# A later load of the q, k, v weights and no products of zeros ahead of the first scores, in a one-layer language-model tower on eight cores

## What was changed

Two edits. The transfer of the q, k, v weights (and the biases behind it in SyncE's list) waits for the second gather. All the `fill` units between the first transposes (`E0.0`) and the first scores (`M0.0`), 43 products in 19 units, are taken from TensorE's list; four units (7 products) ahead of `E0.0` and all behind `M0.0` stay.

```diff
     "pe": (
-        "warm.0 fill23.0@1 fill4.0@2 fill8.0@3 fill17.0@1 E0.0@B fill5.0@1 fill10.0@2 fill13.0@3 fill18.0@1 fill6.0@3 "
-        "E1.0@C h0.0@A E2.0@B E3.0@A fill11.0@3 fill7.0@3 h1.0@A fill3.0@1 E0.1@B fill9.0@2 fill12.0@2 x0.0@A fill19.0@3 "
-        "E1.1@L fill1.0@2 v0.0@C E2.1@B x1.0@A fill26.0@3 fill27.0@3 R0.0@C E3.1@L I0.0@L fill28.0@3 E0.2@B fill29.0@2 "
-        "h0.1@C bias.0@A h1.1@A E1.2@C R1.0@B v1.0@A I1.0@L fill30.0@2 E3.2@B h0.2@C x0.1@A fill31.0@3 x1.1@L E2.2@B "
-        "fill32.0@1 M0.0@C M1.0@B M2.0@A h1.2@L M3.0@C M4.0@A fill25.0@1 M5.0@C fill21.0@3 M0.1@B T.0@C R0.1@A M1.1@C "
+        "warm.0 fill23.0@1 fill4.0@2 fill8.0@3 fill17.0@1 E0.0@B E1.0@C h0.0@A E2.0@B E3.0@A h1.0@A E0.1@B x0.0@A E1.1@L "
+        "v0.0@C E2.1@B x1.0@A R0.0@C E3.1@L I0.0@L E0.2@B h0.1@C bias.0@A h1.1@A E1.2@C R1.0@B v1.0@A I1.0@L E3.2@B h0.2@C "
+        "x0.1@A x1.1@L E2.2@B M0.0@C M1.0@B M2.0@A h1.2@L M3.0@C M4.0@A fill25.0@1 M5.0@C fill21.0@3 M0.1@B T.0@C R0.1@A "
...
             if item == "loadqkv":
+
+                sp.wait_ge(gathered[1], 16)
                 sp.dma_start(stage, w_qkv.rearrange("(k p) c -> p k c", p=P)).then_inc(qkv_in, 16)
                 sp.dma_start(bqk[:], b_qk).then_inc(qkv_in, 16)
```

## What the kernel has to compute

```python
# x: (32, 512) token ids; tables of 256, 64 and 16 columns; C = 256, 16 heads of 16
h = sum over i of where(lo_i <= x < hi_i, table_i[x - lo_i] @ w_i, 0)
n = layernorm(h)
q, k, v = heads(n @ wq.T + bq), heads(n @ wk.T + bk), heads(n @ wv.T + bv)
q, k = rope(q), rope(k)
h = h + (softmax(causal(q @ k.T / 4)) @ v) @ wp.T + bp
n = layernorm(h); prev = n shifted by one token
xr, xk = mu_r * n + (1 - mu_r) * prev, mu_k * n + (1 - mu_k) * prev
h = h + sigmoid(xr @ W_r.T) * (square(relu(xk @ W_k.T)) @ W_v.T)
```

## The kernel as it stood

| | before |
|---|---|
| median of 3 runs | 284.93 us (284.77 to 288.22) |
| profiled execution, own time | 287.64 us |
| its span (core 6, the slowest) | 285.8 us |
| spans of the 8 cores | 283.8, 280.5, 281.2, 282.9, 281.7, 283.3, 285.8, 282.2 us |
| mean granted clock of the 8 cores | 0.994, 0.999, 1.000, 0.994, 1.000, 0.984, 0.988, 0.999 |
| busy on core 6: PE, DVE, ACT, POOL | 262.7 (92%), 216.4 (76%), 167.5 (59%), 169.8 us (59%) |
| all products of zeros, L595 (67) | 20.3 us |

### One profiled run, no edit

One profiled execution on the slowest core, in us unless ns is written; L12 is line 12 of the kernel. 1 busy time (PEld: TensorE's weight loads), 2 busy tenths in 40 slices (PEclk: granted clock), 3 DMA queues, 4 the chain that ended last, 5 costly groups with the idle time before them and its releaser, 6 DMA issues.

```text
span 285.8 us, 6100 instructions; the slowest of 8 cores (280.5 to 285.8 us)
## 1 busy us (share of the span) xinstructions
PE 262.7 (92%) x2085; PEld 172.2 (60%) x2085; DVE 216.4 (76%) x547; ACT 167.5 (59%) x262; POOL 169.8 (59%) x211
## 2 busy tenths in 40 slices
PE   8589997999999999999999999999999999978992
PEld 3256675864744544746765856667557666447892
DVE  6306254799898799888899876998994996586955
ACT  1015515331669646586759867448888757843870
POOL 4216917892558928355867258775884585745521
PEclk9779999999999999999999999999999999999999
DMA  4582118123203523412410341443142102000004
GB/s 99 177 254 65 48 48 204 28 69 131 74 5 108 170 71 126 142 46 80 166 25 20 111 144 40 122 142 107 28 167 75 54 32 77 2 1 2 0 4 145
DMA packets 19668, 24.36 MB, mean 85 GB/s; under 512 B 6853, under 2 KB 11030, under 8 KB 19638
## 3 DMA queue, kind: packets, MB, share of 16 engines
q1 hardware_dynamic: 17910, 19.65, 23.2%
q0 software_dynamic: 768, 2.75, 3.3%
q10 hardware_dynamic: 960, 1.57, 1.9%
HBM read 7.18 MB, written 2.20 MB: 33 GB/s over the span
## 4 chain that ended last, share of the span: by engine, by line
PE 58%; DVE 16%; DMA 7%; POOL 6%; ACT 5%; issue 4%; SPq 2%; ACTq 0%; DVEq 0%; POOLq 0%
PE ps_pv L466 8%; PE ps_L L576 4%; PE ps_L L521 4%; PE ps_pv L595 4%; DVE ps_C L860 3%; PE ps_A L499 3%; PE ps_C L499 3%; DMA emb<-in_table,row_id 3%; DVE ps_B L860 3%; DMA inv_dram<-inv_sums 2%; PE ps_B L452 2%; PE ps_L L534 2%; PE ps_C L435 2%; PE ps_A L452 2%; DVE ps_A L860 2%
## 5 line engine op out<-in xcount | busy, mean ns | idle before, releaser
L1015 POOL TENSOR_SCALAR_AFFINE_SELECT probs<-probs 128x512 f32<-128x512 f32 x64 | 41.3, 654 | 42.7 <-ACT probs L654 35.6
L466 PE MATMUL ps_pv<-probs,vx 128*17 128x128 f32 (+3 forms) x512 | 43.2, 437 | 0.4 <-POOL probs L1015 0.2
L654 ACT ACTIVATE probs<-ps_A 128x1024 f32<-128x1024 f32 (+2 forms) x34 | 30.1, 884 | 8.2 <-PE ps_A L452 8.0
L860 DVE CUSTOM_DVE_ANT_0 ps_C<-ps_C,cst 128x512 f32<-128x512 f32 (+1 forms) x52 | 31.5, 645 | 4.3 <-PE ps_C L435 4.2
L654 ACT ACTIVATE probs<-ps_B 128x1024 f32<-128x1024 f32 (+2 forms) x33 | 29.3, 887 | 7.5 <-PE ps_B L452 6.7
L654 ACT ACTIVATE probs<-ps_C 128x1024 f32<-128x1024 f32 (+2 forms) x29 | 25.3, 871 | 10.7 <-PE ps_C L452 7.3
L860 DVE CUSTOM_DVE_ANT_0 ps_B<-ps_B,cst 128x512 f32<-128x512 f32 (+1 forms) x44 | 27.5, 664 | 1.5 <-PE ps_B L435 1.0
L1023 POOL DMA_INDIRECT emb<-in_table,row_id x16 | 16.3, 1017 | 18.1 <-PE ps_B L487 8.7
L841 DVE BATCH_NORM_STATS2 ln_stats<-h 128x6 f32<-128x256 f32 x28 | 10.4, 411 | 14.9 <-ACT h L681 14.9
L860 DVE CUSTOM_DVE_ANT_0 ps_A<-ps_A,cst 128x384 f32<-128x384 f32 (+1 forms) x32 | 18.9, 632 | 2.5 <-PE ps_A L435 2.3
L466 PEld LDWEIGHTS ps_pv<-probs,vx 128*17 128x17 f32 x512 | 10.1, 96 | 17.2 <-issue 8.4
(11 more groups left out here) (357 smaller groups left out, 703.2 us busy)
## 6 DMA issues: line engine op xcount, KB each, us to landing
qs<-qk_hi SPq DMA_DIRECT2D x28, 128.0 KB, 2.6
ks<-qk_hi SPq DMA_DIRECT2D x28, 128.0 KB, 2.6
ks<-qk_lo SPq DMA_DIRECT2D x14, 128.0 KB, 2.6
qs<-qk_lo SPq DMA_DIRECT2D x14, 128.0 KB, 2.8
y<-y_raw SPq DMA_DIRECT2D x48, 32.0 KB
inv_rows<-inv_dram SPq DMA_DIRECT2D x12, 128.0 KB
out_h<-gate SPq DMA_DIRECT2D x6, 256.0 KB, 2.3
probs<-in_w_qkv SPq DMA_DIRECT2D x1, 768.0 KB
```

What stands on the lines that cost most here:

```text
L466: mm = pe.matmul(ps_pv[32 * hd:32 * hd + D + 1, P * sbk:T], vx[par][:, sbk, HG * g + hd, :], probs[sbk][:, hd % 2, hd // 2, :], start=(sbk ...
L654: act.activation(to, src, ACT.Exp, scale=SCALE).then_inc(emptied[SLOT[item, key]], 1)
L860: dve.tensor_tensor_reduce(out=src, in0=src, in1=mask[:, T - width:T], scale=1.0, scalar=LOWEST, op0=ALU.add, op1=ALU.max, accum_out=rowma ...
L1015: pool.affine_select(out=diag, in_=diag, compare_op=ALU.is_ge, fill=0.0, base=0, pattern=[[0, HG], [1, P]], channel_multiplier=-1).then_in ...
```

## On the chip

New time over old: 0.992, so faster.

The changed kernel takes 284.59 us (median of 20 runs, 283.04 to 288.04); the kernel before, run again to 20 runs, takes 286.6 us (284.77 to 288.52). The ratio is 0.992, with a 95% interval of 0.9894 to 0.9947: faster by 0.8%, less than the 1.4% forecast. Slow runs (3 of the 20 after), in which the cores of one half of the chip ran longer at a lower clock, are left out of ratios and of averages over runs. Two of the first three runs of before, whose median of 284.93 us the prediction starts from, are the lowest two of its 20.

A forecast was written before the change was run, and what follows sets the result against it. The prediction took one chain through all engines to bound the front, and TensorE, at 92%, the rest. From 284.9 us it took 8 us gained and added 4 us of lost clock: 281 us, range 276.5 to 286.5.

The forecast's parts named there:

- The early gathers: Before the first transposes: with the weights behind, both gathers land by about 8.5 us, gaining 3 and 4.3 us on core 6.
- terms of 3 and 4.3 us: Core 6's gains before its first and second transposes; on core 1 the same two were nearer 0.3 and 2.2 us.
- Later products in the way, 1.5 us: Products of zeros after the second transposes: most fill real waits, some 1.5 us stand in the way.
- The split of the weights on VectorE, 1 us back: On VectorE before the first scores: the split of the weights comes to bind and takes back 1 us.
- The clock at the front: Between first x transposes and v: over 2 us without work drops some cores' clock, costing about 4 us on the slowest.
- the way to 291 us: Low clock through the whole front stretch doubles about 13 us of TensorE work: 284.9 - 7 + 13; slower by over 2%: 0.08.
- What it gains the rest of the kernel should keep: After the first scores: the rest of the kernel, 92% TensorE, should keep what the front chain gains.
- 284.9 - 8 + 4: Whole kernel: 284.9 us before, less about 8 us gained on core 6, plus about 4 us of clock loss: 281 us.

The follow-up runs named there:

- the one with seventeen: The whole change with 17 products of zeros put back in three waits (before first v, before first q, k, near 40 us), against the kernel before: 281.87 us, 0.9769.

## Review

### Why the prediction was wrong

The forecast was 281 us, 3.9 us under the 284.93 us it knew of; measured are 284.59 us, 2.0 us under the 286.6 us of 20 runs of before, and a ratio of 0.992. The time lies in the range and the ratio on the forecast side, but the gain is about half of the one forecast. (First scores, below, are the moment when VectorE begins on the first scores of attention; clock drops are stretches at a granted clock of 0.50; the front is all that lies before the first scores.)

The step that failed is the sum: it takes what one bad core of one execution could win, 8 us, off the median of three runs. The main cause of the measured outcome, shown by the parts: moving the weights alone earns as much as the whole change (0.9901 of before, with an interval of 0.9864 to 0.9938), and taking the 43 products of zeros away earns nothing net (alone it gives 1.0038, 0.9996 to 1.0079). It brings the first scores forward by about 3 us on a core that keeps its clock, and it made seven of eight cores lose the clock. With 11 of the 43 put back into two waits no core lost it there, and the kernel takes 0.9831 of before (0.9757 to 0.9906, from four runs).

- **The early gathers: right on core 6, too little on core 1.** Forecast were both gathers by about 8.5 us and terms of 3 and 4.3 us on core 6, the slowest before. Its first two transposes moved from 11.48 and 16.41 us to 8.85 and 9.18 us: 2.6 us for the first term and, by the difference, 4.6 us for the second. On core 1 the two were taken for 2.5 us; its second transposes moved from 12.70 to 8.62 us, 4.1 us. Of these, 1.4 us are not the change's: the seven products of zeros ahead of the first transposes, which both kernels have, began at 8.21 us before and at 6.78 us after.
- **Later products in the way, 1.5 us: about right.** With all products kept and the weights later, core 6 took 44.8 us from its first transposes to the first scores (8.51 to 53.3 us); without them and with no drop, core 3 took 41.4 us (8.71 to 50.1 us). Of the 3.4 us, 2.2 are the ten products between the first and second transposes, which leaves 1.2 us for the rest.
- **The split of the weights on VectorE, 1 us back: too much.** On core 0 after, the second half of h was copied by 19.65 us and its statistics began at 20.19 us, behind the split: 0.5 us on that core.
- **The clock at the front: right in kind, too dear.** Forecast was a drop on some cores after a stretch of over 2 us with no work, at 4 us on the slowest. There was no such stretch: two waits of 1.25 and 1.5 us with little work around them (3.40 of 6 us on core 2) went ahead of the drop; seven of eight cores dropped, six of them at 25.5 to 27.1 us. From the first transposes to the first scores, core 3, with no drop, took 41.4 us; cores 0, 2 and 4, with 6.8 us at 0.50, took 43.7 us, 2.3 us more; cores 5, 6 and 7, with 3.4 us at 0.50, 1.2 to 1.5 us more; core 1, with two such drops and a wait of 1.0 us for a gather, 2.9 us more. That the clock stays low through the whole stretch, the way to 291 us, did not come about. Section "What's actually happening" of the page "TensorE: Matmul & The Clock Gate" in the Trainium skill says that the slow clock is the default and that activity releases it; this drop agrees: 0.50 came behind the 3.40 of 6 us, and 1.00 came back while TensorE was busy without a break (3.00 of 3 us, 31 to 34 us on core 2).
- **"What it gains the rest of the kernel should keep": failed.** The stretch from the first scores to the end grew from 226.3 to 227.6 us. Two cores dropped again at 102 us and took 15.0 us for a stretch of 12.3 us, one dropped at 121 us. On four cores VectorE waited 2.1 to 2.4 us near 113 us for the attention output, which made the next group of heads take 14.1 us on core 3, where 13.1 us is the rule. With the 11 products back no core had either, and the rest took 226.6 us.
- **The sum "284.9 - 8 + 4": this is the step that failed.** The time came out 3.6 us over the 281 us. The base gives 1.7 us of it: the median of 20 runs of before is 286.6 us. The gain gives the other 1.9 us: 2.0 us between the medians of 20 runs, where 3.9 us were forecast. The 8 us are those of core 6 of one execution, which had both front losses (the wait of 3.13 us and the slow ten products), and that execution, at 287.64 us, ran 1.0 us over the median of 20. In it three cores had a front drop, and their first scores came 4.4 to 7.5 us earlier after; on the five that had none they came 2.5 to 3.9 us earlier. In the profiled pair the slowest core did gain 4.5 us (285.8 to 281.3 us). But averaged over the timed runs (18 of before, made beside the experiments, and 17 after) the mean core went from 283.0 to 279.4 us (3.7 us less by the unrounded spans) and the slowest from 285.3 to 282.3 us (3.0 us less). The change replaces a loss that three of eight cores had by one that seven had, at different sizes, and later drops add to it; the time is the worst of eight draws. The cores show it: with only the weights moved, the mean core took 280.4 us and the slowest 282.2 us over ten runs; with the products gone as well, 279.4 and 282.3 us. The mean core gained 1.1 us more, the slowest nothing (the two kernels were timed in different sessions).

Core 1 before, with the kept products of zeros, the short wait and the ten products at full clock:

```profile
8.21 1.67 PE L595 MATMUL ps_pv<-warm 128*128 128x512 bf16 x7
10.19 0.52 PE L487 MATMUL ps_B<-cst,emb 128*128 128x128 f32 x3 [0.31 <-DMA emb<-in_table,row_id]
10.54 2.32 PE L595 MATMUL ps_pv<-warm 128*128 128x512 bf16 x10
12.70 0.49 PE L487 MATMUL ps_C<-cst,emb 128*128 128x128 f32 x3
```

The clock dent at 102 us on core 0 after, in windows of the same columns as above:

```profile
98.00:102.00 4.00, 3.14 (x22) 1.58 (x23) 3.96 (x12) 2.99 (x4) 0.64 (x1) 1.00 0.25 61
102.00:106.00 4.00, 4.00 (x29) 2.46 (x33) 3.49 (x9) 2.51 (x5) 3.36 (x4) 0.53 0.44 134
106.00:110.00 4.00, 4.00 (x28) 0.85 (x20) 1.83 (x7) 0.84 (x1) 4.00 (x4) 0.62 0.32 106
```

And the wait on core 3 after, VectorE's row and the transfers of SyncE's queue that it waits for:

```profile
115.26 0.25 DVE L959 RECIPROCAL inv_sums<-sums 128x16 f32<-128x16 f32 x1 [2.34 <-DMA y<-y_raw]
```

```profile
109.39 0.60 SPq L372 DMA_DIRECT2D sums<-y_raw  x1
110.03 2.41 SPq L375 DMA_DIRECT2D y<-y_raw  x4
```

Open: whether the change makes the drop at 102 us more likely. The kernel before has it on one core of eight (at 103.8 us), the changed one on two, the one with six late products on three (99.3 to 102.2 us), the one with seventeen on one (99.7 us), those with only the weights moved, with only the products gone and with eleven back on none; eight cores of one execution each are too few to tell. Open too is why those transfers land late on four cores; no run was made for it. Both belong to the stretch behind the first scores, so what took that part of the gain is seen but not explained.

### What to carry to other kernels

A product of zeros has two prices: in a real wait it was free here and kept the clock, between two ready steps it was pure delay. So take away those that stand between ready steps (ten of them held 2.2 us here) and keep those that fit into waits; 11 of 43 in two waits gave 1.7% under before (0.9 to 2.4%), where taking all away gave 0.8% (0.5 to 1.1%). Where the time is that of the slowest of several cores, price a loss by how many cores have it and what else they lose, not by the worst core of one profile, and take the base from as many runs as there are.

### What was not expected of the hardware

- In the changed kernel the clock fell near 27 us with no idle stretch over 1.51 us ahead: TensorE had worked 3.40 of the 6 us before on core 2, and 3.42 of 6 us on core 4 of the kernel with six products of zeros put in near 40 us. With 11 products of zeros in the waits, 5.30 of 6 us on core 2, it stayed on all eight cores. Core 3 of the changed kernel, with the same program, 3.41 us of work in the 6 us over the same steps and the same waits (1.24 and 1.50 us), kept 1.00 up to the end of its work at 278 us; so the share of work alone did not decide. The page "TensorE: Matmul & The Clock Gate" of the Trainium skill, section "What's actually happening", says that the monitor's period runs freely and is not reset by the start of a kernel; cores with equal waits and unequal clocks agree with that, though no run here isolates it.
- 768 KB of weights in flight delayed a gather issued at the same time: with the weights early the first transposes began at 10.2 to 11.5 us, with them behind the second gather, in all five kernels that have it so, at 8.2 to 9.6 us, right behind the kept products and with no wait.
